# Pairwise interactions: bf16 outer products scaled by v v^T, replaced by float32 Gram matrices of x*v

**Profiler page.** The page is one execution under the profiler, slowest core; times in us unless marked ns, Lnnn a source line. Parts: engine busy times, 40 slices in busy tenths (PEclk is TensorE's granted clock), DMA queues, the critical chain, the costliest instruction groups (busy, mean ns, idle before and its releaser), DMA issues.

```text
span 345.2 us, 4371 instructions
## 1 busy us (share of the span) xinstructions
PE 147.8 (43%) x1286; PEld 47.1 (14%) x1286; DVE 301.9 (87%) x264; ACT 67.5 (20%) x67; POOL 42.5 (12%) x40
## 2 busy tenths in 40 slices
PE   4645554454444444444444444444444444443100
PEld 2211111111111111111111111111111111111000
DVE  4999999999999999998998998998998998998800
ACT  3321122222221221221221221221221221221000
POOL 5699980000000000000000000000000000000000
DMA  7999999999999999999999999999999999999997
GB/s 154 328 408 405 408 407 357 408 408 408 409 408 408 408 409 409 408 408 409 408 408 408 408 410 408 408 408 409 408 408 408 409 408 408 408 408 407 408 408 274
DMA packets 69747, 136.41 MB, mean 395 GB/s; under 512 B 2512, under 2 KB 4080, under 8 KB 69744
## 3 DMA queue, kind: packets, MB, share of 16 engines
q1 hardware_dynamic: 69456, 135.75, 102.4%
q0 software_dynamic: 144, 0.52, 0.6%
q10 hardware_dynamic: 144, 0.10, 0.1%
HBM read 1.62 MB, written 134.74 MB: 395 GB/s over the span
## 4 chain that ended last, share of the span: by engine, by line
SPq 59%; DVE 18%; DMA 8%; issue 7%; DVEq 1%; PE 1%; ACT 0%
SPq L137 57%; DVE inter L338 18%; DMA out_dram<-inter 8%; SPq L136 1%; DMA v_sb<-in_L_rec_v_dram 1%; DVEq L52 1%; SPq L143 0%; DVEq L335 0%; DVE parts L316 0%; DVE parts L321 0%; PE slot L211 0%; PE slot L247 0%; ACT sides L289 0%; PE slot L199 0%; DVEq L337 0%
## 5 line engine op out<-in xcount | busy, mean ns | idle before, releaser
L338 DVE TENSOR_TENSOR inter<-slot,vv 128x1024 f32<-128x1024 f32 x256 | 297.9, 1219 | 22.1 <-DMA out_dram<-inter 19.9
L211 PE MATMUL slot<-sides 9*128 9x256 bf16 x1024 | 79.2, 402 | 125.9 <-DVE inter L338 125.0
L297 ACT ACTIVATE sides<-slot 128x1024 bf16<-128x1024 f32 x63 | 64.5, 1024 | 241.9 <-PE slot L199 241.9
L199 PE MATMUL slot<-parts,pick_left 96*128 (+1 forms) x128 | 52.1, 407 | 45.2 <-DVE inter L338 44.5
L199 PE MATMUL slot<-parts,pick_right 96*128 (+1 forms) x128 | 53.9, 421 | 0.0
L211 PEld LDWEIGHTS slot<-sides 9*128 9x128 bf16 x1024 | 18.2, 105 | 187.0 <-DVE inter L338 110.8
L199 PEld LDWEIGHTS slot<-parts,pick_left 96*128 96x128 bf16 x128 | 16.3, 127 | 79.6 <-DVE inter L338 38.2
L199 PEld LDWEIGHTS slot<-parts,pick_right 96*128 96x128 bf16 x128 | 17.0, 133 | 4.0
L184 POOL TENSOR_TENSOR linear<-x_sb,w_sb 32x768 f32<-32x768 f32 x5 | 9.0, 1798 | 0.0
L175 POOL TENSOR_TENSOR rest<-x_sb,parts 64x768 f32<-64x768 f32 x5 | 8.2, 1636 | 0.4
L180 POOL TENSOR_TENSOR rest<-rest,parts 32x768 f32<-32x768 f32 x5 | 8.2, 1632 | 0.4
(11 more groups left out here) (17 smaller groups left out, 7.3 us busy)
## 6 DMA issues: line engine op xcount, KB each, us to landing
out_dram<-inter SPq DMA_DIRECT2D x124, 1024.0 KB, 13.4
out_dram<-inter SPq DMA_DIRECT2D x8, 512.0 KB, 3.4
x_sb<-in_r_x_dram SPq DMA_DIRECT2D x3, 480.0 KB, 7.0
out_dram<-linear POOLq DMA_DIRECT2D x1, 512.0 KB, 10.3
x_sb<-in_r_x_dram ACTq DMA_DIRECT2D x2, 32.0 KB, 2.0
x_sb<-in_r_x_dram SPq DMA_DIRECT2D x1, 32.0 KB, 2.3
w_sb<-in_L_rec_w_dram ACTq DMA_DIRECT2D x1, 32.0 KB, 3.3
v_sb<-in_L_rec_v_dram SPq DMA_DIRECT2D x1, 16.0 KB, 2.2
```

The costliest lines, as they stand in the source:

```text
L199: mm = pe.matmul(to[:, s, side * F:(side + 1) * F], pick[:, e:e + STEP, :].rearrange("p e k -> p (e k)"), parts[:, bass.ds(r * F, F)], sta ...
L211: return pe.matmul(pair_slot(u, 2 * s + g // 2)[:, g % 2, t * F:(t + 1) * F], rows[:, 0, t::H], rows[:, 1, :], start=True, stop=True)
L297: act.activation(sides[:, u, :, :, :].rearrange("p s a f -> p s (a f)"), sides_slot((u - 1) % UNITS)[:, :, :], ACT.Copy).then_inc(sides_re ...
L338: dve.tensor_tensor(inter[:, s, 2 * k:2 * k + 2, :], pair_slot(s // 2, 2 * (s % 2) + k)[:, :, :], vv_twice, ALU.mult).then_inc(pair_scaled, 1)
```

**Timings so far.**

- time, median of 3 runs: 347.39 us (347.29 to 347.52)
- span of the profiled execution: 345.2 us
- VectorE busy: 301.9 us (87%)
- TensorE busy, matmuls: 147.8 us (43%)
- ScalarE busy: 67.5 us (20%)
- written to DRAM: 134.74 MB, 395 GB/s over the span

**Reference program.**

```python
linear = w * x
vv = v @ v.T
inter = jnp.einsum('bi,bj,ij->bij', x, x, vv)
return jnp.concatenate([linear, inter.reshape(B, -1)], axis=1)
```

**Modification.** Each 32-row tile now holds x*v of two batches, 16 rows each. The float32 sides are `moving` (32 rows x 256) and `fixed`, in which every column stands twice, once for either batch, with the other batch's 16 rows zero. One float32 matmul of a tile (128 columns of `fixed` against 256 of `moving`) gives every fourth row of both batches' 256 x 256 output, final, with no factor vv behind it. A group is eight batches: 16 such matmuls, two in each PSUM bank, plus one float32 matmul that spreads the next group's x over the 128 partitions. VectorE makes the next sides from that and copies three of the eight banks to SBUF; ScalarE copies five. A partition of `inter` now holds four consecutive rows of a batch's matrix, 4 KB of DRAM in one piece. A store is still 1 MB; the first group goes out in four stores of 512 KB. `inter` has eight slots of a whole group. The split of x into parts is gone, and GpSimd makes the linear terms in one operation.

```diff
+    TILE = 32
+    PAIRS = P // TILE
+    GROUP = 2 * PAIRS
+    GROUPS = B // GROUP
+    QUADS = F // 4
+    CHUNK = TILE
+    LOOP = 8
+    LOOPS = GROUPS // LOOP
+    OUTS = 8
+    STEPS = OUTS + 1
+    BANKS = 8
+    BY_ACT = (0, 2, 4, 6, 7)
+    BY_DVE = (1, 3, 5)
...
+        moving = [sb(f"moving{n}", [P, F]) for n in range(2)]
+        fixed = [sb(f"fixed{n}", [P, 4, QUADS, 2]) for n in range(2)]
+        inter = sb("inter", [P, LOOP, PAIRS, 4 * F])
+        bank = [ctx.enter_context(nc.psum_tensor(f"bank{n}", [P, 2, F], fp32)) for n in range(BANKS)]
...
+        def place(o):
+            return o if o < PAIRS else o + 1
+        def bank_at(i, pos):
+            return bank[(STEPS * i + pos) % BANKS]
+        TURNED = bank_at(0, PAIRS)
...
+            for s in range(PAIRS):
+                if s != 1:
+                    sp.wait_ge(act_moved, (3, 0, 4, 5)[s])
+                if s % 2 == 1:
+                    sp.wait_ge(dve_moved, (0, 3, 0, 2)[s])
+                sp.dma_start(inter_out[2 * s:2 * s + 2, :].rearrange("b (q f) -> q b f", q=QUADS),
+                             inter[:, 0, s, :]).then_inc(stored[0], DMA)
+            for n in range(1, GROUPS):
+                for h in range(2):
+                    sp.wait_ge(act_moved, n * len(BY_ACT) + (3, 5)[h])
+                    sp.wait_ge(dve_moved, n * len(BY_DVE) + (3, 2)[h])
+                    rows = inter_out[n * GROUP + h * 4:n * GROUP + (h + 1) * 4, :]
+                    sp.dma_start(rows.rearrange("b (q f) -> q b f", q=QUADS),
+                                 inter[:, n % LOOP, 2 * h:2 * h + 2, :]).then_inc(stored[n % LOOP], DMA)
...
+            def spread_next(r, i):
+                g = (i + 1) % PER_CHUNK
+                c = r * (LOOP // PER_CHUNK) + (i + 1) // PER_CHUNK
+                pe.matmul(bank_at(i, PAIRS)[:, 0, :], pick[:, g, :], x_sb[:, bass.ds(c * F, F)],
+                          start=True, stop=True).then_inc(spread, 1)
+            def make_block(r, i, half, first, last_waits=False):
+                for t in (0, 1):
+                    for s in range(PAIRS):
+                        pos = place(half * PAIRS + s)
+                        if last_waits and t == 1 and s == PAIRS - 1:
+                            wait_bank(r, i, PAIRS)
+                        if t == 0 and not (first and STEPS * i + pos < BANKS):
+                            wait_bank(r, i, pos)
+                        rows = slice(s * TILE, (s + 1) * TILE)
+                        row = 2 * half + t
+                        mm = pe.matmul(bank_at(i, pos)[:, t, :],
+                                       fixed[i % 2][rows, row, :, :].rearrange("p q c -> p (q c)"),
+                                       moving[i % 2][rows, :], start=True, stop=True)
+                        if t == 1:
+                            mm.then_inc(made, 1)
+            def make_group(r, i, first, last):
+                pe.wait_ge(sides_ready, r * LOOP + i + 1)
+                more = not (last and i == LOOP - 1)
+                begun = first and i == 0
+                make_block(r, i, 0, first, more and not begun)
+                if more:
+                    if begun:
+                        pe.wait_ge(pick_ready, 1)
+                        pe.wait_ge(x_loaded, DMA)
+                        pe.wait_ge(vT_ready, 2)
+                    spread_next(r, i)
+                make_block(r, i, 1, first)
...
+            pe.wait_ge(v_repeated, 1)
...
+                mm = pe.matmul(TURNED[:, 0, h * P:(h + 1) * P],
+                               v_wide[:, h, :, :].rearrange("p e k -> p (e k)"),
+                               ident[:, :], start=True, stop=True)
+            mm.then_inc(turned, 1)
...
+            def move_group(r, i, first):
+                n = r * LOOP + i
                 if not first:
+                    act.wait_ge(stored[i], r * (2 * DMA) + (2 * DMA if i == 0 else 0))
+                for o in BY_ACT:
+                    act.wait_ge(made, n * OUTS + (o + 1))
+                    s, half = o % PAIRS, o // PAIRS
+                    act.activation(inter[:, i, s, half * 2 * F:(half + 1) * 2 * F],
+                                   bank_at(i, place(o))[:, :, :].rearrange("p t f -> p (t f)"),
+                                   ACT.Copy).then_inc(act_moved, 1)
...
+            def spread_sides(r, i, first):
+                n = r * LOOP + i
+                dve.wait_ge(spread, n + 1)
+                if first and i == 0:
+                    dve.wait_ge(vT_ready, 2)
+                else:
+                    dve.wait_ge(made, n * OUTS)
+                spread_x = bank_at(i, PAIRS)[:, 0, :]
+                dve.tensor_tensor(moving[(i + 1) % 2][:, :], spread_x, vT[:, :], ALU.mult)
+                dve.tensor_tensor(fixed[(i + 1) % 2][:, :, :, :].rearrange("p t q c -> p q t c"),
+                                  spread_x.rearrange("p (q t a) -> p q t a", t=4, a=1).to_broadcast([P, QUADS, 4, 2]),
+                                  vT_blocks[:, :, :].rearrange("p (q t) c -> p q t c", t=4),
+                                  ALU.mult).then_inc(sides_ready, 1)
...
+            def move_group(r, i, first, last):
+                n = r * LOOP + i
+                if not first:
+                    dve.wait_ge(stored[i], r * (2 * DMA) + (2 * DMA if i == 0 else 0))
+                for o in BY_DVE:
+                    if o == 5 and not (last and i == LOOP - 1):
+                        spread_sides(r, i, first)
+                    dve.wait_ge(made, n * OUTS + (o + 1))
+                    s, half = o % PAIRS, o // PAIRS
+                    dve.tensor_copy(inter[:, i, s, half * 2 * F:(half + 1) * 2 * F],
+                                    bank_at(i, place(o))[:, :, :].rearrange("p t f -> p (t f)")).then_inc(dve_moved, 1)
...
-                        dve.tensor_tensor(inter[:, s, 2 * k:2 * k + 2, :],
-                                          pair_slot(s // 2, 2 * (s % 2) + k)[:, :, :], vv_twice,
-                                          ALU.mult).then_inc(pair_scaled, 1)
```

More of the change, by code:

```diff
@@ L57, in sem @@
             return ctx.enter_context(nc.semaphore(name))
[L59 to L64, removed]
+        x_sb = sb("x_sb", [CHUNK, CHUNKS * F])
+        x_wide = sb("x_wide", [P, F])
+        w_sb = sb("w_sb", [CHUNK, F])
+        linear = sb("linear", [CHUNK, CHUNKS, F])
@@ L65, in pairwise_interactions @@
         ident = sb("ident", [P, P])
-        pick_left = sb("pick_left", [PARTS * ROUND, ROUND, QUAD], bf16)
-        pick_right = sb("pick_right", [PARTS * ROUND, ROUND, QUAD], bf16)
+        pick = sb("pick", [CHUNK, PER_CHUNK, P])
+        block_mask = sb("block_mask", [P, 2])
         v_sb = sb("v_sb", [P, H, K])
[L69 to L76, removed]
@@ L91, in pairwise_interactions @@
+        zeroed = sem("zeroed")
         ident_ready = sem("ident_ready")
[L92 to L93 removed]
+        pick_ready = sem("pick_ready")
+        mask_zeroed = sem("mask_zeroed")
+        mask_ready = sem("mask_ready")
+        turned = sem("turned")
         vT_ready = sem("vT_ready")
[L95 to L103, removed]
+        v_repeated = sem("v_repeated")
+        spread = sem("spread")
         sides_ready = sem("sides_ready")
[L105 to L108, removed]
+        made = sem("made")
@@ L109, in pairwise_interactions @@
+        act_moved = sem("act_moved")
+        dve_moved = sem("dve_moved")
+        stored = [sem(f"stored{j}") for j in range(LOOP)]
         linear_made = sem("linear_made")
         linear_stored = sem("linear_stored")
-        def load_x_first(engine, a):
-            engine.dma_start(x_sb[a * ROUND:(a + 1) * ROUND, 0:F], x[0:ROUND, :]).then_inc(x_first_loaded, DMA)
         block = ctx.enter_context(nc.Block())
@@ L120, in _ @@
             sp.dma_start(v_sb[:, :, :], v.rearrange("(h p) k -> p h k", p=P)).then_inc(v_loaded, DMA)
[L121 to L145, removed]
@@ L146, in _ @@
-            sp.wait_ge(early_stored, EARLY * DMA)
-            for s in range(STEPS):
-                sp.wait_ge(step_stored[s], DMA * ROUNDS)
+            sp.dma_start(x_sb[:, :].rearrange("p (c f) -> p c f", f=F), x.rearrange("(c p) f -> p c f", p=CHUNK)).then_inc(x_loaded, DMA)
+            for s in range(PAIRS):
[5 more added lines that the diff above has]
+                             inter[:, 0, s, :]).then_inc(stored[0], DMA)
@@ new lines, in _ @@
+            for n in range(1, GROUPS):
[5 more added lines that the diff above has]
+                                 inter[:, n % LOOP, 2 * h:2 * h + 2, :]).then_inc(stored[n % LOOP], DMA)
+            for i in range(LOOP):
+                sp.wait_ge(stored[i], 2 * DMA * LOOPS + (2 * DMA if i == 0 else 0))
@@ L166, in _ @@
-            pool.wait_ge(w_loaded, DMA)
[L167 to L187, removed]
@@ L188, in _ @@
-            pool.wait_ge(linear_made, 1 + LOTS)
-            pool.dma_start(linear_out.rearrange("(r p) f -> p r f", p=ROUND),
```

(149 more changed lines are left out.)

76 lines of the change are left out of this document (23 added, 53 removed).

**After the run.** Slower: a run takes 1.1% more time than it did.

The changed kernel takes 351.06 us (350.73 to 351.23, 4 runs) against 347.34 us before (346.75 to 347.52, 4 runs): the ratio is 1.011, with a 95% interval of 1.0095 to 1.0124. It is slower by 1.1%, where 340 us was forecast. The profiled execution took 351.23 us and has a span of 349.4 us, 4.2 us longer than before.

What follows compares the result with a forecast made beforehand. The prediction took the stores to bound the kernel before and after: 347.4 us, minus about 10 for larger pieces, plus about 3 for a later first store, gives 340 us, range 332 to 362.

Steps and rivals of the forecast that it cites:

- The limit: Whole kernel: the stores stay the limit, 64 groups taking 329 us; VectorE and ScalarE copies fit into a group's 5.14 us.
- TensorE's sum: TensorE per group: with four tiles together, 16 x 0.96 / 4 + 0.96 = 4.8 us, just within the stores' time.
- the 0.96 us per float32 matmul: TensorE: a float32 matmul over 256 columns put at about 0.96 us, from two in 2.07 us on one tile.
- the 5.14 that the stores were given: Stores per group: eight batches are 2.1 MB, so at 408 GB/s a group has 5.14 us.
- The later start: Start of the kernel: the first store starts later because the tile must multiply in float32 first, about 3 us lost.
- The pieces: Stores: 4 KB for 2 KB halves the pieces and their fixed cost, an estimated 2 to 4% of 329 us, about 10 us.
- The named way to the other side: TensorE: halves of a float32 matmul wait for each other, 8.6 us a group, about 560 us; slower overall had chance 0.31.

Runs made afterwards that it cites:

- the stores alone: Kernels keeping only the stores, computing nothing and without the linear terms; unpadded 371.65 us with 2 KB pieces, 348.80 with 4 KB.

**Why the prediction was wrong.**

**The limit: right; TensorE's sum: right in part by luck.** The prediction said that the stores would stay the limit, with TensorE just fast enough at 4.8 us for a group of eight batches. They did: VectorE waits 109.9 us for stores and ScalarE 90.0. But the 0.96 us per float32 matmul, from which the 4.8 us are added up, do not come out of the row that they were read from: two took 2.07 us, 1.04 each, which gives 5.2 us a group, over the 5.14 that the stores were given. Nor did the sum have the clock in it. Measured, four row tiles do work at once in float32, 1.15 us for eight matmuls, and a group takes TensorE 3.47 us at a granted clock of 1.00 and 5.2 us at 0.50, level with the stores (5.2 us at 405 GB/s). The DMA share stays at 1.02 all the same.

**The later start: right in size.** It was put at 3 us. The first store is issued 1.6 us later, 11.68 instead of 10.11 us, the rate is lower until 30 us, and by 100 us the changed kernel is 1.15 MB behind, 2.8 us.

**The pieces: the step that failed.** The prediction took 2 to 4% off the stores' time, about 10 us, because 4 KB pieces halve the number of fixed costs. It assumed that nothing else in the change touches what a piece costs. The price itself, an estimate with no row behind it, came out right: with the stores alone and the buffer on a multiple of 256 bytes, 4 KB instead of 2 KB took 346.17 to 336.99 us, 9.2 us. But the change also reshaped the SBUF buffers ahead of the store buffer, so that this one begins at byte 64288 of each partition, 32 past a multiple of 256, instead of 78592, which is a multiple. That is the main cause of the outcome: off a multiple, each piece costs its engine about 6 ns more, and the rate is 405 GB/s instead of 420. On the stores alone with 4 KB, a start off a multiple cost 11.8 us (336.99 to 348.80), more than the larger pieces had gained. Shifting the kernel before by 32 bytes, with nothing else changed, cost it 24 us (347.3 to 371.3 us, 408 to 379 GB/s). With 2 KB pieces put back the changed kernel took 370.74 us, so that off a multiple the larger pieces are worth 19.7 us. Padding the changed kernel by 224 bytes, which puts its buffer on a multiple, brought 420 GB/s, but not the time: a second limit stands close behind, as told below.

In time per piece and engine (16 x bytes / rate), from the stores alone:

```
                         1 KB      2 KB      4 KB      8 KB
128 past a multiple    48.2 ns   86.3 ns  161.4 ns  311.7 ns   (340, 379.5, 406, 420.5 GB/s)
on a multiple             -      80.1 ns  155.7 ns     -       (409, 421 GB/s)
```

Each further 2 KB costs 75 ns in either row; what is left over is about 11 ns a piece off the multiple and 4.5 ns on it. The Trainium skill (DMA: Bandwidth & Descriptors, "How a descriptor splits into AXI transactions") says that a descriptor is cut at multiples of 256 bytes, and that one that starts off them fetches bytes it does not use. The runs agree that such a start costs time, and give it a price: about 6 ns a piece. It is the same 32 and 128 bytes off (379 and 379.5 GB/s with 2 KB, 405 and 406 with 4 KB), so it does not grow with the bytes fetched in vain. The same page ("Where 436 GB/s comes from") gives a ceiling of 435 GB/s for the ports of SBUF. An estimate from the 75 ns for 2 KB on 16 engines is 437 GB/s; no run held more than 421.

**What the prediction could not see, and would have failed by all the same.** With the padding alone the changed kernel took 350.32 us, no clear change from the 351.06 without it, though it moved 420 GB/s and had all but one engine's data out at 336 us. One of the 16 engines that share every store had fallen 11 us behind. The runs with stores alone tie this to the number of instructions that the compute engines carry out beside the stores: 5,120 matmul and weight-load instructions brought 337 to 348 us, 6,200 tiny operations on VectorE and ScalarE 358, 800 long copies 339, or 2.3 to 3.5 ns for each instruction (one run each). The kernel before ran 869 instructions in the 100 us from 100 us on, the padded one 1507, mostly float32 matmuls, each of which is two matmul and two weight-load instructions. The price is not the same everywhere: in the padded changed kernel, at 420 GB/s, the lag grew by 2.9 ns for each instruction, in the kernel before, at 408, by 1.0, and in the changed kernel without padding, at 405, by 0.6, so that there it stays below 3 us and costs little. That the late engine has less to spare the faster the others go would fit these numbers; it was not tested.

**The named way to the other side** was TensorE as the limit, 560 us, if the halves of a float32 matmul waited for each other. That did not happen; the slower outcome came by a way that the prediction did not name.

**What stays open.** By what path an instruction holds up one engine was not found. The traces that show it are those of recorded executions, and every timed run has a span and a clock on record as well, so the runs do not tell the instruction from its record. And when one engine was left out of a store in 16, the single late share disappeared, but the kernel still took 350 to 351 us, with the shares spread out and the rate at 410 to 416 GB/s; why was not found, nor whether the engine left out was the late one.

**What to carry to other kernels.**

When the stores are the limit, look up where the store buffer begins in SBUF before and after a change: a new or resized buffer ahead of it can cost or give 3 to 7% through its place alone, and a few bytes of padding settle that. The time follows only as far as the next limit lets it: it fell by 12 and 25 us with the stores alone, and by less than 1 us in the changed kernel. Count pieces and their fixed cost, but check the price in the kernel's own place, by putting the old piece size back in the new kernel. A higher rate in the middle of a run is not a shorter run: look at the last 15 us for an engine that works alone.

**What was unexpected of the hardware.**

- The start of a store's source in SBUF changes the rate of the whole stream: 409 GB/s on a multiple of 256 bytes and 380 at 128 past one, with 2 KB pieces; 421 and 406 with 4 KB.
- Beside 4 KB stores on a multiple of 256 bytes, one engine of 16 loses 2.3 to 3.5 ns for each instruction on the compute engines; in the kernel before, in 2 KB pieces, it loses 1.0 ns, and in the changed kernel off a multiple 0.6 with 4 KB pieces and nothing with 2 KB. The Trainium skill (DMA: Bandwidth & Descriptors, "Latency and other measured facts") has two engines that are usually slower and guesses at descriptor rings of the software queue; here the lag came with the stores beside one kind of work, where that queue had no transfer; which engine was late the runs do not show.
- TensorE's granted clock is 1.00 over the first 30 us of the changed kernel and 0.67 from 100 to 200 us, where TensorE is busy for 87% of the time; before, with 44%, it is 1.00 in every stretch. Of the two levels, 2.4 and 1.2 GHz, 0.67 is a mix. In the run of stores beside matmuls on constants TensorE was busy for 121.5 of 122 us, and the clock stayed at 1.00. The fall cost the store stream nothing here, but left no room: at 0.50 a group takes 5.2 us, as long as its stores.
